# Diagonals built after the second norm, and the per-head queries as three 16-bit products with weights split earlier

## What was changed

It moves GpSimd's building of `diag` from the start to behind the second norm; loads `wq` ahead of the experts' weights and splits it into 16-bit halves (hi on ScalarE, lo on GpSimd) ahead of the third norm; replaces each fp32 query product by three 16-bit ones, two chunks to a bank, for which VectorE makes the lo half of the normed rows; hands the hi halves of the first expert from GpSimd to ScalarE, and moves other hi halves later; deals GpSimd's expert steps anew (6 after the third norm, 8 in the loop, 7 after it, 3 after the gates, and 8 after the last norm; before, the first expert whole and 2 steps of the second ahead of the third norm, then 8, 7, 4, 3 and 4); brings a transpose, a query product and the split of the context forward in stage A; and moves the transposes of the gates and the experts' biases one expert step later.

```diff
 WKVSCALE = 256
+WQSCALE = 256
 W1SCALE = 256
...
         wo = sb("wo_sb", [P, CH, P])
+        wqhi = sb("wqhi", [P, CH * P], F16)
+        wqlo = sb("wqlo", [P, CH * P], F16)
         qT = sb("qT", [P, CH, N])
...
+        wq_hi, wq_lo, xq_ok, xq_hi, xq_lo = map(sem, ("wq_hi", "wq_lo", "xq_ok", "xq_hi", "xq_lo"))
         e_hi, e_split, d_hi, d_lo, d_x32, d_lg, d_lgs, d_gap, d_tanh, d_gate, d_gt, d_gtc, d_b2, d_b2a = map(sem, (
...
         NORM_D = 3
-        E_C = E - 2
+        E_C = E - 4
...
             sp.wait_ge(a_p, JP)
-            load_expert(0)
-            for e in range(1, 3):
-                load_expert(e)
             sp.dma_start(wq[:, :], t["wq"]).then_inc(ld_wq, 16)
-            for e in range(3, 6):
+            for e in range(0, 6):
                 load_expert(e)
...
-            pool.wait_ge(ld_wa, 16)
-            pool.wait_ge(ld_cols, 16)
-            pool.tensor_tensor(diag[:, :, :], ident.unsqueeze(1).to_broadcast([P, PE_H, P]),
-                               cols[:, C_W2:C_W2 + PE_H].unsqueeze(2).to_broadcast([P, PE_H, P]),
-                               ALU.mult).then_inc(b_diag, 1)
             pool.wait_ge(ld_wk, 16)
...
-            MADE = tuple(range(1, E))
+            MADE = tuple(range(E))
...
             def split_rest():
-                for e in range(1, E):
+                for e in range(E):
                     if e == E - 2:
...
             invert(1, 1)
+            pool.wait_ge(ld_wa, 16)
+            pool.wait_ge(ld_cols, 16)
+            pool.wait_ge(xn_ok, 2 * J)
+            pool.tensor_tensor(diag[:, :, :], ident.unsqueeze(1).to_broadcast([P, PE_H, P]),
+                               cols[:, C_W2:C_W2 + PE_H].unsqueeze(2).to_broadcast([P, PE_H, P]),
+                               ALU.mult).then_inc(b_diag, 1)
             split_kv(wv, wvhi, wvlo, wv_split, ((4, 8),))
             add_bias(blk(rows, R_BOUT), 2 * J, bias_b)
-            for _ in split_steps(0):
-                pass
+            halves = [slice(HALF * 2 * i, HALF * 2 * (i + 1)) for i in range(2)]
+            pool.wait_ge(wq_hi, 2)
+            grown = [own.did(pool.tensor_scalar(wq[:, part], wq[:, part], float(WQSCALE), 0.0, ALU.mult, ALU.add))
+                     for part in halves]
+            for ready, part in zip(grown, halves):
+                own.after(ready)
+                pool.tensor_tensor(wqlo[:, part], wq[:, part], wqhi[:, part], ALU.subtract).then_inc(wq_lo, 1)
             rest = split_rest()
-            go_on(rest, 2)
             invert(2, 0, 1.0 + LN_EPS, LN_EPS * LN_EPS)
...
             pool.wait_ge(xn_ok, 3 * J)
-            go_on(rest, 8)
+            go_on(rest, 6)
             for u in range(2 * UNITS):
...
                                    ALU.mult).then_inc(c_norm, 1)
-                if 5 <= u < 2 * UNITS - 4:
+                if u == 2 or 5 <= u < 2 * UNITS - 4:
                     go_on(rest, 1)
-            go_on(rest, 4)
+            go_on(rest, 7)
             pool.wait_ge(d_gate, 1)
...
             turn_x(0, 0, bank(TURN[0]))
+            turn_x(0, 1, bank(TURN[1]))
             pe.wait_ge(ld_ctx, 16)
...
             keys_a(0)
-            turn_x(0, 1, bank(TURN[1]))
             queries_a(0)
             keys_a(1)
+            queries_a(1)
             scores_a(0)
-            queries_a(1)
             scores_a(1)
...
-            def queries(chunks):
-                for c in chunks:
-                    if c < 2:
-                        pe.wait_ge(f_copy, NF - 1 + c)
-                    elif c < 4:
-                        pe.wait_ge(q_copy0, c - 1)
-                    else:
-                        pe.wait_ge(q_copy, c - 3)
-                    pe.matmul(bank(FILL[c % 2])[:, 0:HALF], blk(wq, c), pair(x32, 0), start=True, stop=True).then_inc(q_mm, 1)
+            def query_pair(p, d):
+                b = bank(FILL[d % 2])
+                chunks = [(blk(b, JP * i, JP), P * (2 * d + i)) for i in range(2)]
+                pe.wait_ge(wq_lo, 1 + d // 2)
+                pe.wait_ge(xq_hi, p + 1)
+                for dst, at in chunks:
+                    pe.matmul(dst, wqhi[:, at:at + P], pair(xhi, p), start=True, stop=False)
+                    pe.matmul(dst, wqlo[:, at:at + P], pair(xhi, p), start=False, stop=False)
+                    if d == 0:
+                        pe.wait_ge(xq_lo, p + 1)
+                    ins = pe.matmul(dst, wqhi[:, at:at + P], pair(xlo, p), start=False, stop=True)
+                return ins
+            def queries(d):
+                if d < 2:
+                    pe.wait_ge(f_copy, NF - 1 + d)
+                elif d == 2:
+                    pe.wait_ge(q_copy, 1)
+                else:
+                    pe.wait_ge(q_copy0, 1)
+                query_pair(0, d).then_inc(q_mm, 1)
...
-                if d < 2:
-                    pe.wait_ge(q_copy0, d + 3)
+                if d == 0:
+                    pe.wait_ge(q_copy, 2)
+                elif d == 1:
+                    pe.wait_ge(q_copy0, 2)
                 else:
                     pe.wait_ge(q_copy1, d - 1)
-                for i in range(2):
-                    ins = pe.matmul(bank(FILL[d % 2])[:, HALF * i:HALF * (i + 1)], blk(wq, 2 * d + i), pair(x32, 1),
-                                    start=True, stop=True)
-                ins.then_inc(q_mm1, 1)
+                query_pair(1, d).then_inc(q_mm1, 1)
...
-                if n == 0:
-                    pe.wait_ge(q_copy0, 2)
-                    pe.wait_ge(q_copy, CH // 2 - 2)
-                elif n == 1:
-                    pe.wait_ge(q_copy, CH - 4)
-                    pe.wait_ge(q_copy0, 4)
+                if n < 2:
+                    pe.wait_ge(q_copy, n + 1)
+                    pe.wait_ge(q_copy0, n + 1)
                 elif n == 2 * JP:
...
-            pe.wait_ge(xT_ok, 5)
-            pe.wait_ge(ld_wq, 16)
-            queries(range(2))
+            queries(0)
+            queries(1)
             turn_x(2, 1, bank(TURN[1]))
-            queries(range(2, CH - 2))
+            queries(2)
             scores(0)
-            queries(range(CH - 2, CH))
-            pe.wait_ge(xT_ok, 6)
+            queries(3)
             queries_1(0)
...
                     layer1(s + 2)
-                if s == 1:
+                if s == 2:
                     turn_gates(0)
-                elif s == 2:
+                elif s == 3:
                     expert_biases(0)
...
             copy_x(0, 0)
+            copy_x(0, 1)
             act.wait_ge(ld_cols, 16)
...
             copy_ka(0)
-            copy_x(0, 1)
             copy_qa(0)
...
                 copy_fill(f)
+            def upper_wq(i):
+                part = slice(N * i, N * (i + 1))
+                act.wait_ge(ld_wq, 16)
+                act.activation(wqhi[:, part], wq[:, part], ACT.Copy, scale=float(WQSCALE)).then_inc(wq_hi, 1)
             copy_x(1, 0)
-            upper_w1(1)
+            upper_wq(0)
             copy_x(1, 1)
-            upper_w2(1)
+            upper_wq(1)
             act.wait_ge(b_s, 2)
...
                                bias=c1[:, h:h + 1]).then_inc(b_r, 1)
-            def copy_x_c(p):
+            def upper_xq(p):
                 act.wait_ge(turned, 2 * J + JP * (p + 1))
-                act.activation(pair(x32, p), bank(TURN[p])[:, 0:HALF], ACT.Identity, scale=cols[:, C_GAMMA:C_GAMMA + 1],
-                               bias=cols[:, C_BETA:C_BETA + 1]).then_inc(xT_ok, 1)
-            upper_w1(2)
-            upper_w2(2)
+                act.activation(pair(xhi, p), bank(TURN[p])[:, 0:HALF], ACT.Identity, scale=cols[:, C_GAMMA:C_GAMMA + 1],
+                               bias=cols[:, C_BETA:C_BETA + 1]).then_inc(xq_hi, 1)
+            upper_w1(0)
+            upper_w2(0)
             copy_fill(10)
-            upper_w1(3)
+            upper_w1(1)
             copy_fill(11)
-            upper_w2(3)
+            upper_w2(1)
             copy_fill(12)
...
             copy_fill(14)
-            copy_x_c(0)
+            upper_xq(0)
             copy_fill(15)
...
-            def copy_q(c):
-                act.wait_ge(q_mm, c + 1)
-                act.activation(qT[:, c, 0:HALF], bank(FILL[c % 2])[:, 0:HALF], ACT.Copy, scale=-SCALE_C).then_inc(q_copy, 1)
+            def copy_q(d):
+                act.wait_ge(q_mm, d + 1)
+                act.activation(qT[:, 2 * d:2 * d + 2, 0:HALF], bank(FILL[d % 2]).rearrange("p (c n) -> p c n", n=HALF),
+                               ACT.Copy, scale=-SCALE_C / WQSCALE).then_inc(q_copy, 1)
...
-            upper_w1(4)
-            upper_w2(4)
+            upper_w1(2)
             act.wait_ge(ld_b2e, 16)
             act.activation(b2hi[:, :], b2e[:, :], ACT.Copy, scale=float(B2SCALE)).then_inc(b2_hi, 1)
-            for c in range(2, CH - 2):
-                copy_q(c)
-                if c == 3:
-                    copy_x_c(1)
-            upper_w1(5)
-            upper_w2(5)
+            copy_q(0)
+            upper_w2(2)
+            upper_xq(1)
```

(45 more changed lines are left out.)

## The computation

```python
x = x + L0_xattn(layernorm(x), ctx)   # one head of 128, softmax over the 32 best of 128 keys
x = x + L0_ffn(layernorm(x))          # 64 channels, each through 16 hidden relu units: W1, b1, W2
x = x + L1_xattn(layernorm(x), ctx)   # second layernorm inside (gamma, beta), then 16 heads of 64:
#   q = xn @ w_q                      # 128 -> 1024
#   k, v = split(ctx @ w_kv)          # 128 -> 2 x 1024
#   out = softmax(q k / 8) v @ w_out, times tanh(gate)
x = x + L1_ffn(layernorm(x))          # 8 experts 128 -> 512 -> 128, gelu, the 2 best experts weighted by gate
return x
```

## Where the time went without the edit

| | before |
|---|---|
| measured, median of three | 131.78 us |
| profiled execution | 132.15 us, span of its slowest core 130.4 us |
| spans of the eight cores | 129.2 to 130.4 us |
| granted TensorE clock | 0.999 to 1.000 on every core |
| busy share of the span | TensorE 92%, ScalarE 81%, VectorE 75%, GpSimd 55% |
| chain that ended last | TensorE 63%, GpSimd 9%, VectorE 9%, ScalarE 8%, issue 6%, DMA 3% |
| fp32 queries, first pair, second pair | 4.6 us and 4.3 us of TensorE (16 instructions each) |

### Its profile

One profiled execution on the slowest core, in us unless ns is written; L12 is line 12 of the kernel. 1 busy time (PEld: TensorE's weight loads), 2 busy tenths in 40 slices (PEclk: granted clock), 3 DMA queues, 4 the chain that ended last, 5 costly groups with the idle time before them and its releaser, 6 DMA issues.

```text
span 130.4 us, 3293 instructions; the slowest of 8 cores (129.2 to 130.4 us)
## 1 busy us (share of the span) xinstructions
PE 119.4 (92%) x1162; PEld 92.9 (71%) x1162; DVE 98.2 (75%) x290; ACT 105.0 (81%) x297; POOL 72.1 (55%) x93
## 2 busy tenths in 40 slices
PE   6947999779989999899999979997999999999992
PEld 2324644346445687788888869996989999999991
DVE  0699999578554698778668885579899896857782
ACT  4128996789788884999998985899899999999940
POOL 2088488899559983979899588074791000000000
PEclk9999999999999999999999999999999999999999
DMA  4992087999900000000000000000000000100001
GB/s 105 231 298 88 0 197 200 306 270 334 312 10 3 0 5 0 0 0 3 5 3 0 5 0 0 5 0 0 5 0 0 5 3 0 40 8 0 5 0 40
DMA packets 4420, 8.10 MB, mean 62 GB/s; under 512 B 620, under 2 KB 1460, under 8 KB 4404
## 3 DMA queue, kind: packets, MB, share of 16 engines
q1 hardware_dynamic: 4404, 7.89, 21.3%
HBM read 7.63 MB, written 0.26 MB: 61 GB/s over the span
## 4 chain that ended last, share of the span: by engine, by line
PE 63%; POOL 9%; DVE 9%; ACT 8%; issue 6%; DMA 3%; DVEq 0%; POOLq 0%
PE ps L586 6%; PE ps L678 5%; PE ps L679 5%; PE ps L680 5%; PE ps L597 5%; PE ps L628 5%; PE ps L611 5%; PE ps L634 4%; PE ps L636 4%; PE ps L635 4%; PE ps L529 4%; DVE xn L1016 3%; DMA x_res<-x 3%; PE ps L555 3%; POOL pr L402 2%
## 5 line engine op out<-in xcount | busy, mean ns | idle before, releaser
L903 ACT ACTIVATE pr<-ps,nmax 128x128 f32<-128x128 f32 x64 | 22.7, 386 | 3.8 <-DVE nmax L1149 3.7
L402 POOL TENSOR_TENSOR pr<-pr,prec 128x512 f32<-128x512 f32 x16 | 16.6, 1042 | 6.3 <-DVE prec L1157 6.3
L961 ACT ACTIVATE kT<-ps,cols_sb 128x256 f32<-128x256 f32 x44 | 17.2, 474 | 2.1 <-PE ps L636 1.7
L1263 DVE TENSOR_TENSOR kT<-kT 128x1024 f16<-128x1024 f32 x10 | 13.6, 1363 | 5.2 <-ACT kT L975 5.2
L634 PE MATMUL ps<-xhi,w1hi 128*128 128x256 f16 x64 | 17.4, 273 | 0.0
L635 PE MATMUL ps<-xlo,w1hi 128*128 128x256 f16 x64 | 17.4, 273 | 0.0
L636 PE MATMUL ps<-xhi,w1lo 128*128 128x256 f16 x64 | 17.4, 272 | 0.0
L678 PE MATMUL ps<-w2hi,kT 128*128 128x128 f16 x88 | 15.3, 219 | 0.1
L679 PE MATMUL ps<-w2lo,kT 128*128 128x128 f16 x88 | 15.3, 219 | 0.0
L680 PE MATMUL ps<-w2hi,kT 128*128 128x128 f16 x88 | 15.3, 219 | 0.0
L1149 DVE TENSOR_REDUCE nmax<-ps 128x4 f32<-128x512 f32 x16 | 10.9, 679 | 5.0 <-PE ps L586 5.0
(11 more groups left out here) (167 smaller groups left out, 340.7 us busy)
## 6 DMA issues: line engine op xcount, KB each, us to landing
w1raw<-w SPq DMA_DIRECT2D x8, 256.0 KB, 8.4
w2raw<-w SPq DMA_DIRECT2D x8, 256.0 KB, 9.3
wk_sb<-wk SPq DMA_DIRECT2D x1, 512.0 KB, 6.0
wv_sb<-wv SPq DMA_DIRECT2D x1, 512.0 KB, 7.9
wq_sb<-wq SPq DMA_DIRECT2D x1, 512.0 KB, 7.7
wo_sb<-wo SPq DMA_DIRECT2D x1, 512.0 KB, 11.0
wa_sb<-wa SPq DMA_DIRECT2D x2, 192.0 KB, 5.0
rows_sb<-rows SPq DMA_DIRECT2D x1, 320.0 KB, 7.0
```

The costliest lines, as they stand in the source:

```text
L402: pool.tensor_tensor(pv, pv, prec[:, u % 4, :].unsqueeze(2).to_broadcast([P, 4, P]), ALU.mult).then_inc(c_norm, 1)
L903: ins = act.activation(blk(pr[:, u % 4, :], a), blk(bank(u % 4), a), ACT.Exp, scale=-1.0, bias=nmax[:, u % 4, a:a + 1], accum_out=psums[:, ...
L961: act.activation(hid[s % 3][:, c, :], bank(L1[c])[:, 0:HALF], ACT.Gelu, scale=1.0 / W1SCALE, bias=cols[:, C_MB1 + k:C_MB1 + k + 1]).then_i ...
L1263: dve.tensor_tensor(hlo[s % 3], hid[s % 3], hhi[s % 3], ALU.subtract).then_inc(d_hlo, 1)
```

## A guess before measuring

Bound by a norm-to-norm chain through VectorE, ScalarE and GpSimd up to the queries, then TensorE; 2.8 us earlier, mostly lost to GpSimd's two late experts, leaving about 1.1 us gained: 130.7 us, range 128.8 to 131.9 us.

## Timing with the edit

Change in run time: +0.36%.

The changed kernel takes 132.39 us, the median of 22 runs, and the kernel before 131.99 us, also of 22: the ratio is 1.0036, with a 95% interval from 1.0022 to 1.0051. The change makes the kernel slower by 0.36%. That lies outside the predicted range of 128.8 to 131.9 us.

The account below looks back on a forecast made before the run.

Parts of the forecast that it names:

- GpSimd's order: Behind the last norm GpSimd splits two experts instead of one; eighth ready at 99.1 to 100.0 us, TensorE stopping twice.
- the queries: Three 16-bit products replace fp32 query instructions: near 4 us of TensorE less, 1.1 us counted at the third score product.
- its own sum: With everything 2.8 us earlier, the eighth expert's first layer starts only 0.1 to 1.0 us earlier than before.
- the diagonals: Moved off the start: second pair of normed blocks from 2.61 to some 0.8 us, 1.7 us less up to third norm.
- the expert's length: GpSimd's split of the eighth expert behind the last norm: ready 3.5 to 4.4 us after the seventh.
- the gates: Gates' transposes, for which TensorE waits 0.87 us, come a step later: about 1 us more gained.
- 1.7 us of slack: Before the change, last expert's split ended at 98.36 us, its first layer began at 100.08 us.
- The prediction's way to a slower kernel: Front's chain gains less than 1.5 us while GpSimd's two experts are stretched as much as the last was: 132.3 us.
- the row that the forecast was built on: At the start, the second pair of normed blocks takes 2.61 us while GpSimd builds the diagonals; expected some 0.8 us.

## Looking back

### Why the prediction was wrong

**The main cause of the outcome.** GpSimd writes the lo half of each expert's weights, their second 16-bit part, and TensorE cannot start an expert before it. The change leaves two experts' lo halves, where there was one, to be written behind the last norm. Each takes 4.4 us there, and TensorE waits for them twice, 2.4 us in all. With one expert's share of that work left out and every other operation in its slot, the changed kernel took 129.55 us where the kernel before took 131.90 us, 2.8 us less than the change by the two ratios; and the kernel before, with nothing altered but that two experts stood behind the norm, became 2.5 us slower (134.86 against 132.38 us). So the change wins 2.3 us and GpSimd's order takes 2.8 us back: 0.4 us slower.

**The step that failed.** The prediction let everything up to the last norm come 2.8 us earlier, 1.7 us at the third norm and 1.1 us by the 16-bit queries; it came 2.1 us earlier, because the queries gave 0.5 us. It then took 1.1 us as the likeliest gain where its own sum gave 0.1 to 1.0 us. With the smaller lead and an expert of 4.4 us, the eighth expert started 0.6 us later than before and not 0.1 to 1.0 us earlier.

**What was right.** The prediction said that GpSimd's order would eat the gain, that TensorE would stop twice, and that from the eighth expert's first layer on each step is TensorE's own: from there to the end the cores take 30.2 us on the mean before, 30.1 us after, and 30.2 us with one expert's lo halves left out. It had the seventh expert ready near 95.6 us (mean 95.68 us) and the eighth at 99.1 to 100.0 us (mean 100.06 us). That these clock times came near is partly luck: they were worked out from core 6 of the kernel before, which ran 0.55 us behind the mean of its cores at the last norm, and this hid most of the missing 0.7 us of lead. The front was predicted 1.7 us earlier at the third norm and was 1.62 us, but the forecast gave all of it to the diagonals, which alone brought 1.1 us; the other 0.5 us came with the remaining moves in the front, which were not tested apart. Sizes of the three terms behind it, the queries, the expert's length and the gates, were off, all to the same side.

**The queries gave half.** Predicted was 1.1 us between the third norm and the third score product; measured 0.52 us (2.14 minus 1.62). The products cost what was read: three 16-bit products start 0.11 us apart. But near 4 us of TensorE were expected from them, and its busy time from the first query product to the third score product fell by 2.1 us (11.80 to 9.70 us), while the stretch became only 0.6 us shorter (12.02 to 11.44 us), since TensorE's idle time in it grew from 0.22 to 1.74 us. Inside it TensorE now waits 0.57 us for the lo half of the normed rows, 0.68 us for a copy of the queries and 0.39 us for the scaled probabilities. VectorE, in order, makes the scaled rows, their lo half and the larger copies ahead of its first row maximum, which starts at 41.75 us, 8.3 us behind the third norm's `var` on its core; before it was 43.16 minus 35.31, 7.85 us. So, measured from the third norm, TensorE's first score product had gained 0.5 us on the mean of the cores (39.33 against 41.43 us) and VectorE's first row maximum had lost 0.4 us, and no more was won up to the third score product. The lead was 2.1 us and not 2.8 us.

**An expert behind the norm took the upper edge.** 3.5 to 4.4 us was allowed for the eighth; it took 4.4 us (96.00 to 100.41 us on core 0). With a lead of 2.1 us, 4.4 us more of GpSimd and the 1.7 us of slack of before, the eighth expert starts 4.4 - 1.7 - 2.1 = 0.6 us later. All three are read from the same traces as the 0.59 us measured, so the sum shows where the time went and proves nothing by closing. The same sum with the predicted 2.8 us gives 0.1 us of gain: the sign hung on the queries' term. The prediction's way to a slower kernel, 132.3 us, asked for less than 1.5 us from the front as well as two fully stretched experts; the second came true, the first did not, and the queries stood in its place.

**The last step of the prediction went beyond its own sum.** It had 0.1 to 1.0 us of gain and then took 1.1 us as likeliest, on the thought that GpSimd might be stretched less. Nothing in the trace spoke for that: VectorE's halving passes, 1.2 us each, come once in each expert step, and the last expert of before had already been stretched by one of them. The upper end of the range, 131.9 us, lay at the time of the kernel before (131.99 us over 22 runs), though the sum came to a gain of as little as 0.1 us. Another 0.2 us of the miss is the starting point, 131.78 us from three runs.

**Two profiled cores mislead, the means do not.** The slack of 1.7 us is the same on every core, but the clock times are not. The kernel before was profiled on its slowest core, where the eighth expert starts at 100.08 us, against a mean of 99.53 us and 99.07 us on the earliest. After, the cores lie within 99.92 to 100.46 us. Compared on those two profiled cores the change looks like a loss of 0.4 us, and on core 6 of both like a gain of 0.1 us; only the means give the 0.6 us.

**The gates were worth nothing.** TensorE's 0.87 us wait for the gates' transposes did vanish when they came a step later, as said, but 0.9 us of waiting for VectorE's weighted sums took its place. With GpSimd's wait out of the way, the later gates changed the time by 0.2 us (129.55 against 129.74 us, intervals overlapping): the sixth expert's first layer started 0.65 us earlier with them, the seventh's 0.03 us.

**The diagonals were the change's best part.** Moved alone, they made the kernel 1.6 us faster (130.77 against 132.38 us, ratio 0.9832 to 0.9914), of which the traces show 1.1 us, from the third norm on. That kernel kept one expert behind the last norm. On core 6 VectorE's second pair of blocks took 2.61 us beside GpSimd's 2.36 us product and 0.60 us without it. The Trainium skill, in "SBUF — State Buffer", section "Who interferes with whom", says of a VectorE instruction in a mode that uses both its ports and a GpSimd instruction that "Whoever issues first gets the shared pair for the whole instruction". The trace agrees: the second block ended at 9.29 us, just behind the product's end at 9.21 us. On the four cores where the product started later, the operation held was another, of 6 columns: on core 0 it took 2.20 us where it takes 0.17 us alone, and ended at 9.70 us, the product at 9.68 us. So the hold does not hang on the row that the forecast was built on, which half of the cores never had.

### What to carry to other kernels

When an engine that is off the critical path gives work to fill its idle time in slices, count how many slices stand behind each fixed event before and after a change; a lead won upstream moves the demand for these slices but not their supply, which is tied to its own event. Compare clock times of two executions per core or on means, not on the two profiled cores alone. And of several moves in one change, measure the one with the plainest row in the trace alone: here it made the kernel 1.6 us faster where the whole made it 0.4 us slower.

### What the runs showed of the hardware that was not expected

- GpSimd's idle time just ahead of the gates was not free. With four more of its operations there, two tiny VectorE operations on 128x2 elements took 1.19 us instead of 0.23 us, a halving pass 2.27 us instead of 1.23 us, the gates were ready 2.9 us later, and the kernel took 133.04 us instead of getting faster (part of it by the clock, below). The Trainium skill, in "SBUF — State Buffer", section "Who interferes with whom", says that a VectorE instruction with two SBUF inputs contends with a GpSimd instruction that reads SBUF; the pass has two such inputs, GpSimd's halving of a weight ran beside it, and the 2.27 us agree.
- In that kernel, the changed one with four more of GpSimd's expert steps ahead of the gates, TensorE, after a wait of 2.0 us, lost part of its clock on five of the eight cores (means 0.985 to 0.987, the others 0.998 to 1.000). Windows of core 7, whose columns are the stretch, the busy time of TensorE, its weight loads, VectorE, ScalarE and GpSimd with their counts, then granted clock, DMA share and GB/s:

```profile
85.00:90.00 5.00, 4.71 (x63) 4.18 (x60) 4.86 (x10) 4.79 (x10) 4.59 (x5) 1.00 0.00 0
90.00:95.00 5.00, 3.02 (x31) 2.65 (x29) 4.38 (x11) 2.11 (x5) 3.00 (x4) 0.77 0.02 3
95.00:100.00 5.00, 5.00 (x57) 4.49 (x56) 4.21 (x8) 3.93 (x9) 3.40 (x3) 0.89 0.00 0
```

  and of core 0 of the same execution, which waited as long and kept it:

```profile
90.00:95.00 5.00, 3.02 (x40) 2.56 (x38) 4.38 (x11) 2.71 (x7) 2.99 (x5) 1.00 0.02 3
```

  A granted clock of 0.77 is a mean of the full 2.4 GHz and the lower level, 1.2 GHz. In shorter stretches of core 7 it was 1.00 up to 92.5 us, through the 1.98 us wait, then 0.50 from 93.0 to 96.0 us while TensorE was busy throughout, and 1.00 again from 97.0 us. Core 7 started the fifth expert's first layer at 88.75 us and core 0 at 88.89 us, the eighth's at 101.08 and 100.26 us, so the fall cost its core near 1.0 us. What decides between the two cores was not found. The changed kernel itself, with waits of 1.04 and 1.34 us, stayed at 1.000.
